# Four score banks, weighted sums in pairs, and two smaller reorderings in a fused transformer block

**Profile.** One profiled execution on the slowest core, in us unless ns is written; L12 is line 12 of the kernel. 1 busy time (PEld: TensorE's weight loads), 2 busy tenths in 40 slices (PEclk: granted clock), 3 DMA queues, 4 the chain that ended last, 5 costly groups with the idle time before them and its releaser, 6 DMA issues.

```text
span 526.8 us, 9421 instructions; the slowest of 8 cores (523.2 to 526.8 us)
## 1 busy us (share of the span) xinstructions
PE 478.4 (91%) x3286; PEld 324.7 (62%) x3286; DVE 407.8 (77%) x873; ACT 260.6 (49%) x596; POOL 265.8 (50%) x354
## 2 busy tenths in 40 slices
PE   3988888889998999998899799999999987999996
PEld 2877777778885766654666555444444325676664
DVE  0899998888675999875468989996768632799965
ACT  2545466665444313235567455666577783423221
POOL 3489999999734787757553004000000120587651
PEclk9999999999999999999899999999999999999999
DMA  7930000000003000000000000000000000000000
GB/s 196 295 84 2 1 1 1 3 0 2 1 1 80 2 0 1 0 0 2 1 0 2 1 3 2 2 2 1 1 2 2 2 1 1 0 12 10 21 10 31
DMA packets 8128, 10.31 MB, mean 20 GB/s; under 512 B 969, under 2 KB 7634, under 8 KB 8018
## 3 DMA queue, kind: packets, MB, share of 16 engines
q1 hardware_dynamic: 8082, 9.71, 6.9%
HBM read 8.60 MB, written 1.05 MB: 18 GB/s over the span
## 4 chain that ended last, share of the span: by engine, by line
PE 58%; DVE 25%; issue 7%; ACT 6%; POOL 4%; DMA 0%; DVEq 0%; ACTq 0%; POOLq 0%
PE ffn_shared_ps L794 7%; PE att_OT_ps L2408 6%; PE ffn_gate_ps L675 6%; PE att_ST L2391 6%; PE ffn_up_ps L675 5%; PE att_MX L1990 5%; DVE att_maxes L2231 3%; PE gla_z_ps L1783 2%; DVE gla_queries L1142 2%; PE ffn_gate_ps L693 2%; PE ffn_p_misc L703 1%; PE ffn_up_ps L703 1%; PE ffn_hT_ps L760 1%; PE gla_score_ps L1725 1%; DVE gla_att L1160 1%
## 5 line engine op out<-in xcount | busy, mean ns | idle before, releaser
L2345 ACT ACTIVATE att_PT<-att_ST 128x512 f32<-128x512 f32 (+3 forms) x192 | 83.1, 493 | 31.7 <-PE att_ST L2394 23.1
L2231 DVE TENSOR_REDUCE att_maxes<-att_MX 128x1 f32<-128x512 f32 (+3 forms) x141 | 83.5, 655 | 15.2 <-PE att_MX L1993 9.2
L206 POOL TENSOR_SCALAR front_rstd<-front_mv 128x1 f32<-128x1 f32 x16 | 7.2, 448 | 127.8 <-DVE front_mv L200 127.4
L2391 PE MATMUL att_ST<-att_QT,att_KT 128*128 128x512 bf16 (+3 forms) x192 | 60.7, 328 | 2.7 <-ACT att_PT L2345 2.1
L1990 PE MATMUL att_MX<-att_KT,att_QT 128*128 128x512 bf16 (+3 forms) x176 | 53.4, 331 | 1.0 <-DVE att_maxes L2231 0.6
L794 PE MATMUL ffn_shared_ps<-wdT,ffn_hqT 128*128 128x256 f32 x192 | 48.5, 394 | 1.4 <-ACT ffn_hqT L632 0.9
L1382 POOL TENSOR_TENSOR gla_keys<-gla_keys,gla_prod 128x256 f32<-128x256 f32 x55 | 42.3, 774 | 3.7 <-PE gla_score_ps L1726 2.6
L794 PEld LDWEIGHTS ffn_shared_ps<-wdT,ffn_hqT 128*128 128x128 f32 x192 | 33.8, 189 | 15.3 <-issue 6.4
L675 PE MATMUL ffn_up_ps<-wuT,ffn_xqT 128*128 128x352 f32 x128 | 43.1, 459 | 0.0
L675 PE MATMUL ffn_gate_ps<-wgT,ffn_xqT 128*128 128x352 f32 x128 | 41.7, 469 | 1.1 <-ACT ffn_xqT L638 1.1
L2408 PE MATMUL att_OT_ps<-att_PT,att_V 128*32 128x512 f32 (+3 forms) x384 | 41.0, 498 | 0.4 <-ACT att_PT L2345 0.4
(11 more groups left out here) (279 smaller groups left out, 1220.7 us busy)
## 6 DMA issues: line engine op xcount, KB each, us to landing
att_KT<-const_fills SPq DMA_DIRECT2D x1, 1024.0 KB, 12.4
att_QT<-const_fills SPq DMA_DIRECT2D x1, 1024.0 KB, 7.8
out<-x_all SPq DMA_DIRECT2D x8, 128.0 KB, 1.7
x_all<-x SPq DMA_DIRECT2D x1, 768.0 KB, 9.5
att_QT<-L_ffn_w_down SPq DMA_DIRECT2D x1, 704.0 KB, 11.7
att_QT<-L_ffn_w_gate SPq DMA_DIRECT2D x1, 640.0 KB, 7.3
att_QT<-L_ffn_w_up SPq DMA_DIRECT2D x1, 640.0 KB, 9.0
gla_mask<-const_level_masks SPq DMA_DIRECT2D x1, 448.0 KB, 11.0
```

The costliest lines, as they stand in the source:

```text
L2231: VE.tensor_reduce(unit_maxima(maxes, u), unit_part(MX[:, u % UNIT_RING, :], u), AX.X, ALU.max).then_inc(done["unit_max"], 1)
L2345: A(PT[:, m % 2, hh, cs:QHALF], ST[:, (GROUP * m + hh) % SCORE_RING, cs:QHALF], ACT.Exp, scale=SCALE_B).then_inc(done["exp"], 1)
L2391: last = mm(ST[:, n % SCORE_RING, cs:QHALF], KT[:, h, kt * P:(kt + 1) * P], QT[:, qh, h, cs:QHALF], start=True, stop=not diag)
```

**Starting point.**

- median of 3 runs: 527.6 us (527.48 to 528.5)
- profiled execution, its own time: 528.58 us
- its span, slowest core: 526.8 us (all cores 523.2 to 526.8)
- busy PE / DVE / ACT / POOL: 478.4 / 407.8 / 260.6 / 265.8 us
- L2345 ACT exponential of the scores: x192, mean 493 ns, 83.1 us
- L2231 DVE maxima of the units: x141, mean 655 ns, 83.5 us
- L2408 PE weighted sums: x384, busy 41.0 us
- L2391 PE scores: x192, busy 60.7 us

**Computes.**

```python
def fp4_linear(x, w):                      # blocks of 16, scale = max|x| / 6
    return jnp.einsum('bsk,nk->bsn', fp4_quant_dequant(x), fp4_quant_dequant(w))
def ffn(x, w_gate, w_up, w_down):          # 256 -> 704 -> 256
    h = jax.nn.silu(fp4_linear(x, w_gate)) * fp4_linear(x, w_up)
    return fp4_linear(h, w_down)
def attn_b(qkv, ...):                      # 16 heads of 16, causal
    q, k, v = (qkv @ W.T + bias for each of the three)
    scores = jnp.einsum('bqhd,bkhd->bhqk', rope(q), rope(k)) / 4
    attn = jax.nn.softmax(jnp.where(causal, -1e30, scores), axis=-1)
    return jnp.einsum('bhqk,bkhd->bqhd', attn, v) @ Wo.T + bo
x = x + attn_a(layernorm(x), ...)
x = x + ffn(layernorm(x), ...)
x = x + attn_b(layernorm(x), ...)
x = x + ffn(layernorm(x), ...)
```

**Patch.** Three things change. In the softmax attention the score ring goes from 3 banks to 4 and the unit ring from 3 to 2, PT holds 4 steps instead of 2, and PE weighs two steps in a row after every second step, with all four scores of the next step issued ahead of it. In the FFN, slot 0 gets its own order on DVE (statistics first, all stages of h of tile 0 ahead of those of x of tile 3), the first h is rescaled after the first stage of slot 1, later rescales move within their slot, and the matmuls on the identity ahead of the first transposes of h are gone (11 per FFN). At the end of the GLA block the bias is split with 3 small DVE operations and 2 ACT copies in place of 7 DVE operations, one of them at the very end, the ninth group of weight transposes moves ahead of the last normalisation, and 7 of 12 identity matmuls there are gone.

```diff
@@ -263,7 +263,7 @@
     tail = INNER - (HK - 1) * P
     HALF = INNER // 2
     idle_before_x = {0: 6}
-    idle_before_h = {1: 11} if attention else {1: 11, tiles: 3}
+    idle_before_h = {} if attention else {tiles: 3}
     x = mem["x"]
     with ExitStack() as ctx:
         done = front.done
@@ -412,8 +412,19 @@
                 V.tensor_copy(proj.rows_of(c, n), proj.rows_bank(c, n)).then_inc(done["p_rows_v"], 1)
 
             def slot(t, p):
+                rescale_first = proj and t >= MATMUL_LAG
                 if proj and t == 2:
                     dve.wait_ge(attention["cleared"], 1)
+                if t == 0:
+                    front.statistics(dve, t + 4)
+                    gated(t, p)
+                    for n in range(STAGES):
+                        H.stage(dve, n, t)
+                        if n == 1:
+                            X.rescale(dve, t + 2)
+                    for n in range(STAGES):
+                        X.stage(dve, n, t + 3)
+                    return
                 if there(t):
                     gated(t, p)
                 if in_parts(t):
@@ -427,18 +438,20 @@
                         H.stage(dve, n, t)
                     if ahead(t + 3):
                         X.stage(dve, n, t + 3)
-                    if n == 1 and there(t - 2):
+                    if n == 0 and t == 1 or n == 2 and rescale_first and there(t - 1):
+                        H.rescale(dve, t - 1)
+                    if n == (2 if rescale_first else 1) and there(t - 2):
                         add_down(t - 2)
                         if proj:
                             project_stats(t - 2)
+                    if n == 2 and t >= 2 and not rescale_first and there(t - 1) and not in_parts(t) and not in_parts(t - 1):
+                        H.rescale(dve, t - 1)
                     if n == 2 and ahead(t + 4):
                         front.statistics(dve, t + 4)
                     if proj and n == 1 and there(t - ROPE_LAG):
                         project_cosines(t - ROPE_LAG)
                     if proj and n == 5 and there(t - PARTS_LAG):
                         project_rest(t - PARTS_LAG)
-                    if n == 2 and there(t - 1) and not in_parts(t) and not in_parts(t - 1):
-                        H.rescale(dve, t - 1)
                     if n == 3 and ahead(t + 2):
                         X.rescale(dve, t + 2)
                     if proj and n == 4 and there(t - TURN_LAG):
@@ -855,7 +868,7 @@
 IDLE_MATMULS = {(-1, "x"): 14, (0, "v"): 4, (0, "level 2"): 3, (0, "x"): 3, (0, "level 4"): 3,
                 (1, "level 2"): 6, (1, "level 64"): 7, (1, "level 4"): 3, (2, "level 2"): 5, (2, "level 64"): 9,
                 (CHUNKS - 2, "level 8"): 9, (CHUNKS - 1, "level 8"): 5, (CHUNKS, "output"): 5,
-                (CHUNKS + 1, "output"): 12, (CHUNKS + 1, "out"): 3}
+                (CHUNKS + 1, "output"): 5, (CHUNKS + 1, "out"): 3}
 
 
 
@@ -868,7 +881,7 @@
 WEIGHT_PIECES = -(-WEIGHT_COLS // WEIGHT_PIECE)
 
 TURN_GROUPS = {FIRST_TURN_SLOT: ([], [0, 1]), FIRST_TURN_SLOT + 1: ([2, 3], [4, 5]),
-               FIRST_TURN_SLOT + 2: ([6, 7], [8])}
+               FIRST_TURN_SLOT + 2: ([6, 7, 8], [])}
 
 
 def weight_groups(held):
@@ -960,10 +973,9 @@
         q_scratch = q_start[0:3].rearrange("p a k n -> p (a k n)")
-        bias_left = [q_scratch[:, 0:3 * D], f[0:3].rearrange("p a n -> p (a n)")]
-        bias_part = [q_scratch[:, 3 * D:5 * D].bitcast(BF16)[:, 0:3 * D],
-                     sig[0:3].rearrange("p a n -> p (a n)").bitcast(BF16)[:, 0:3 * D]]
-        bias_sum = delta[0:3].rearrange("p a n -> p (a n)")
+        q_scratch = q_start[0:3].rearrange("p a k n -> p (a k n)")
+        bias_rest, bias_rounded = q_scratch[:, 0:3 * D], q_scratch[:, 3 * D:5 * D].bitcast(BF16)[:, 0:3 * D]
+        past_first = f[0:3, 0, 0:1]
 
         WB = WEIGHT_COLS // FP4_BLOCK
         ffn_rows, spare = lent[:, 0:WEIGHT_COLS], lent[:, WEIGHT_COLS:]
@@ -1175,27 +1187,19 @@
                 dve.wait_ge(done["ostats"], j + 1)
                 V.bn_aggr(omv[:, p, :], ostats[:, p, :]).then_inc(done["omoments"], 1)
 
-            def split_bias():
+            def split_bias(part):
 
                 rows, to = loads["bias"], attention["w"]["bias"]
-                dve.wait_ge(*loads["att"])
-                V.tensor_copy(bias_part[0], rows[:]).then_inc(done["bias0"], 1)
-                dve.wait_ge(done["bias0"], 1)
-                V.tensor_tensor(bias_left[0], rows[:], bias_part[0],
-                                ALU.subtract).then_inc(done["bias_left0"], 1)
-                V.tensor_scalar(bias_sum, bias_part[0], ident[0:3, 0:1], None,
-                                ALU.mult).then_inc(done["bias_sum0"], 1)
-                dve.wait_ge(done["bias_left0"], 1)
-                V.tensor_copy(bias_part[1], bias_left[0]).then_inc(done["bias1"], 1)
-                dve.wait_ge(done["bias1"], 1)
-                V.tensor_tensor(bias_left[1], bias_left[0], bias_part[1],
-                                ALU.subtract).then_inc(done["bias_left1"], 1)
-                dve.wait_ge(done["bias_sum0"], 1)
-                V.scalar_tensor_tensor(bias_sum, bias_part[1], ident[0:3, 1:2], bias_sum, ALU.mult,
-                                       ALU.add).then_inc(done["bias_sum1"], 1)
-                dve.wait_ge(done["bias_left1"], 1)
-                dve.wait_ge(done["bias_sum1"], 1)
-                V.scalar_tensor_tensor(to[:], bias_left[1], ident[0:3, 2:3], bias_sum, ALU.mult, ALU.add)
+                if part == 0:
+                    dve.wait_ge(*loads["att"])
+                    V.tensor_tensor(past_first, ident[0:3, 1:2], ident[0:3, 2:3], ALU.add).then_inc(done["past_first"], 1)
+                    dve.wait_ge(done["past_first"], 1)
+                    dve.wait_ge(done["bias_rounded"], 1)
+                    V.scalar_tensor_tensor(bias_rest, bias_rounded, past_first, rows[:], ALU.mult,
+                                           ALU.subtract).then_inc(done["bias_rest"], 1)
+                else:
+                    dve.wait_ge(done["bias_rounded"], 2)
+                    V.scalar_tensor_tensor(to[:], bias_rounded, ident[0:3, 2:3], bias_rest, ALU.mult, ALU.subtract)
 
             def weights_largest(n):
 
@@ -1328,13 +1332,14 @@
+                    split_bias(0)
                 if nxt:
                     query_starts(t + 1, p_next)
                     query_level(t + 1, p_next, 0)
 
             dve.wait_ge(loads["ident"], 16)
             in_slots(slot, -2, tiles + 2, DEEP)
+            split_bias(1)
             dve.wait_ge(loads["masks"], 2 * 16)
             for n, name in enumerate(("mask_q", "mask_k")):
                 V.tensor_copy(attention["w"][name][:], loads["score_masks"][:, n, :])
@@ -1609,6 +1614,15 @@
                     last = A(att[first:first + L, p, :, first + L:first + 2 * L], bank, ACT.Copy)
                 last.then_inc(done["att%d" % i], 1)
 
+            def round_bias(part):
+
+                if part == 0:
+                    act.wait_ge(*loads["att"])
+                    act.wait_ge(done["diag"], tiles)
+                else:
+                    act.wait_ge(done["bias_rest"], 1)
+                A(bias_rounded, bias_rest if part else loads["bias"][:], ACT.Copy).then_inc(done["bias_rounded"], 1)
+
             def weights_out(n):
 
                 act.wait_ge(done["w_turned"], n + 1)
@@ -1625,10 +1639,13 @@
                 if t == FIRST_TURN_SLOT + 2:
                     for n in before:
                         weights_out(n)
+                    round_bias(1)
                 if nxt:
                     gates(t + 1, p_next)
                 if last and t - 2 >= 1 and hands_on(t - 2):
                     fade_state(t - 2, p_last)
+                if t == tiles:
+                    round_bias(0)
                 if nxt:
                     angles(t + 1, p_next)
                 for n in PIECES.get(t - 1, ()):
@@ -1930,7 +1947,8 @@
 ROWS_BY_VECTOR = (ROW_GROUPS - 1) * (TILES_B - max(0, TAIL_SLOT - ROWS_LAG))
 
 
-SCORE_RING, UNIT_RING = 3, 3
+SCORE_RING, UNIT_RING = 4, 2
+PT_RING = 4
 
 
 PHASES = [(qh, g) for qh in range(2) for g in range(GROUPS)]
@@ -2186,7 +2204,7 @@
         minus_max = sb("minus_max", [P, NMAX])
         max_parts = sb("max_parts", [P, 2, NMAX], BF16)
         max_rows = sb("max_rows", [2 * NMAX, P], BF16)
-        PT = sb("PT", [P, 2, GROUP, QHALF])
+        PT = sb("PT", [P, PT_RING, GROUP, QHALF])
         OT = sb("OT", [P, QHALF])
         recip = sb("recip", [P, 4, GROUP])
         att = sb("att", [P, TILES_B, D])
@@ -2340,9 +2358,9 @@
                     if hh == 2 and s == 0 and ph > 0:
                         take_half(ph - 1)
                     act.wait_ge(done["scores"], GROUP * m + hh + 1)
-                    if m >= 2:
-                        act.wait_ge(done["weighted"], m - 1)
-                    A(PT[:, m % 2, hh, cs:QHALF], ST[:, (GROUP * m + hh) % SCORE_RING, cs:QHALF],
+                    if m >= PT_RING:
```

(14 more changed lines are left out.)

**Effect.** Run time went up by 3.4%.

The changed kernel took 546.16 us (median of 4 runs, 543.53 to 547.19) against 527.8 us before. The ratio is 1.034, with a 95% interval of 1.0316 to 1.0365: it is 3.4% slower, about 18 us. The forecast was 521.6 us, within 515.5 to 528.

What follows compares the result with a forecast made beforehand. Limits: the last tile's path at GLA's end, a nearly full DVE in the FFN, PE in mid-attention with DVE close early. Gains of 2.3 + 1 + 2.7 = 6.0 us gave 521.6 us, within 515.5 to 528.

Steps and rivals of the forecast that it cites:

- the price of the missing bank: Attention: during a pair of sums DVE has only two units waiting and PE finds unit banks full, 1.7 us taken back.
- The strongest rival: Attention: two unit banks idle DVE 0.7 us in about 20 pairs, losing 14 us, near 534 us; slower given 0.14.
- Pairs of sums: Attention: two weighted sums in a row save a shape switch on PE, 0.1 us for each of 24 pairs, 2.4 us.
- Four score banks: Attention: with four PT buffers they remove ACT's waits at 7 phase boundaries and in the last steps, about 2 us.
- The FFN: Both FFNs and drain: first h about 2 us earlier, DVE nearly full with its work unchanged, so only 1 us gained.
- The end of GLA: Last tile's gate: DVE starts earlier, 1.2 to 1.6 us, and 0.65 us of ACT weight copies go; 2.3 us together.

**Why the prediction was wrong.**

**The main cause.** The change took one of three banks from the ring of units. With that bank taken away and the rest of the change left out (except that PT had four buffers) the kernel took 544.34 us against 527.88 us, a ratio of 1.0317 (1.029 to 1.0345), as much as the whole change within the intervals (1.034, 1.0316 to 1.0365). The four PT buffers are not the cause: a kernel that has them, sums in pairs and three banks in each ring took 529.89 us (1.0044). PE runs its list in order, and a unit whose bank is not yet reduced also holds up the scores behind it. PE's weight loads for units waited 12.2 us for DVE's maxima before, 33.5 us with only the bank taken away and 31.6 us in the changed kernel. DVE's idle time ahead of its reductions, which one would expect to fall when DVE is the one waited for, rose as well, from 15.2 to 26.6 and 31.3 us. That it has one unit less in store whenever PE is held up elsewhere would explain this; no run isolates it. Issue order plays a part of its own in this kernel (with three banks in each ring, the fourth score ahead of the sums took 537.91 us, ratio 1.0192), but it isn't needed for this loss, which is whole with the old order. The Trainium skill, in "PSUM — Partial Sum Buffer", section "Specifications (TRN2)", gives 8 banks a partition; this kernel's four tensors in attention fill exactly that (3 + 3 + 1 + 1 before, 4 + 2 + 1 + 1 after), which is why the fourth score bank had to come out of the other ring.

**The step that failed: the price of the missing bank, set at 1.7 us.** I had reckoned only with the time of the weighted sums, during which two units in store are 1.3 us of DVE's work. The kernel with the same rings and single sums of 1.0 us, shorter than that store, still took 541.81 us (1.0257). The cost arises between the sums, where units and scores alternate: with two banks the third unit waits for the first reduction (0.63 us in one step of the trace) and takes the scores behind it along, so that this step took 3.22 us in place of 2.66. The real price was 16.7 us with three score banks. It does not lie only where DVE is nearly full. With the one bank less, phases 2 to 4 of the attention, in which DVE had been busy for 93% of the time, took 5.9 us more, and phases 5 to 7, in which it had been busy for 74%, took 7.1 us more; the last phase, which has no units, took 17.91 us in both kernels. What the losing phases share is that PE had been busy for 98% and 99% of them, which left it next to no idle time to wait in.

**The strongest rival came near the bank's price, but not by its mechanism.** It let DVE run dry in each pair of sums, as two units are 1.3 us of work and a pair lasts 2 us, put that at 14 us and so the kernel near 534 us; it took 546.16 us. That its 14 us are near what two unit banks did cost, 14 to 17 us, is luck. Without any pair, two unit banks and four for scores took 541.81 us, where this rival has no loss. And pairs added 2.4 us to the stretch of first FFN and attention with two unit banks (293.7 to 296.1 us), no more than the 2.6 us with three (281.2 to 283.8 us), so a pair costs nothing extra when the ring is short.

**Pairs of sums, expected to save 2.4 us, cost about 2.3 us** with three banks in each ring, by the ratio of 1.0044. The saving itself is there, and no smaller than estimated: two full sums in a row hold PE for 1.85 us, against 1.00 us for one alone, 0.15 us less a pair. It was given back, and more. DVE's idle time ahead of its reductions, now in longer stretches without new units, rose from 15.2 to 22.9 us with pairs alone; that the uneven supply is what cost the time is read from this number, not shown by a run.

**Four score banks, expected to bring 2 us.** With two unit banks they did about that: the stretch of first FFN and attention was 296.5 us with three score banks and 293.7 us with four, the fourth score going ahead of the sums with it. The intervals of the two whole-kernel ratios (1.029 to 1.0345 and 1.0207 to 1.0306) overlap, but this stretch agrees within 0.2 us between the cores of either kernel at full clock. The traces have the relief that was expected: the waits of the scores' weight loads for exponentials went from 25.8 us before to 13.3 us in the changed kernel. The term was not the problem; the bank for it came out of a ring that could not spare one.

**The FFN, expected to bring 1 us, lost 3.4 us.** The FFN's part alone took 531.39 us (ratio 1.0065, 1.0042 to 1.0088). The step behind the 1 us was that DVE's work stays the same, and so its time. The new order of slot 0 puts the small stages of x behind those of h, into the time in which POOL rounds h, and two instructions of 0.17 us then took 1.43 and 1.42 us, each until 0.03 to 0.04 us past the end of a POOL instruction. PE then idled 1.93 us where it had idled none, and had no filler left behind it: the granted clock was 0.64 in the two microseconds after, 0.50 in the next two and 1.00 after that. The Trainium skill, "SBUF — State Buffer", section "Who interferes with whom", says that a DVE instruction in a 2-port mode, which `tensor_scalar` can enter, and a POOL instruction exclude each other, and the one that comes second waits for the whole of the other. By that rule these two ends fall where the trace has them; that the two instructions ran in such a mode no run shows. The Trainium skill, "TensorE: Matmul & The Clock Gate", section "What's actually happening", says that the clock's level follows how busy PE has been recently; the trace agrees so far as the clock fell behind the idle stretch. The clock seems to have a part of its own: on a core where it held up to the second FFN, the stretch of first FFN and attention grew by 0.8 us and the second FFN by 1.4 us; on a core with a granted clock of 0.97 from 200 to 260 us the former grew by 3.5 us. No run separates the two causes.

**The end of GLA, expected to bring 2.3 us, brought about that.** On the slowest core the time from PE's end of the last tile's output to the first gate matmul of the FFN fell from 10.57 to 8.24 us, by 2.3 us, and DVE took up that tile 0.03 us after PE had it, instead of 2.1 us. Over all eight cores the first gate matmul came 1.0 to 4.2 us earlier, which includes differences between cores from the kernel's start. Here the path, the wait and the size were right; how the gain divides between the bias and the weight copies no run shows, as this part was not run alone.

**The sum.** The attention's part (15.3 us by its ratio) and the FFN's (3.4 us) less 2.7 us in GLA make 16.0 us; measured were 17.9 us, by its ratio. The difference lies within the intervals.

**What to carry to other kernels.**

Price a buffer by what stands behind the blocked instruction, not by what the slow consumer has in store. Where one in-order engine feeds two consumers in turn and is itself busy nearly all the time, a full ring on one side holds up the other side as well, and there is little idle time to take up such waits: here going from three buffers to two cost ten times what a count of the longest gap said, also in phases where the ring's consumer was busy for only 74% of the time. And moving small VectorE instructions into a stretch in which GpSimd works is not free even if their number stays the same. Look first at the longest times of other instructions of the same kind that already run there: those moved had never taken more than 0.18 us before, but the same operation on 44 columns took 1.3 us at the median and up to 1.59 us where its shortest took 0.18, one of them until 0.04 us past the end of a GpSimd instruction.

**What the runs showed that was not expected.**

- Both sides of a short ring can wait more at once: the wait for DVE of PE's weight loads for units rose by 19.4 us (12.2 to 31.6), and DVE's idle time ahead of its reductions by 16.1 us (15.2 to 31.3).
- Issuing one score of four ahead of the weighted sums instead of behind them, with three banks, cost 10 us (ratio 1.0192, 1.017 to 1.0214), although nothing was added: PE's waits for exponentials right ahead of its scores rose from 2.1 to 8.5 us, while a sum that could run waited behind them.
- A VectorE instruction on 16 columns took 1.43 us, 8 times its usual 0.17 us, next to a GpSimd instruction of 1.67 us and held up the gate product that PE waited for.
